# Transposing the normalised attention rows by DMA in place of TensorE

**Trace summary.** The page is one execution under the profiler, slowest core; times in us unless marked ns, Lnnn a source line. Parts: engine busy times, 40 slices in busy tenths (PEclk is TensorE's granted clock), DMA queues, the critical chain, the costliest instruction groups (busy, mean ns, idle before and its releaser), DMA issues.

```text
span 3367.0 us, 40382 instructions; the slowest of 8 cores (3365.1 to 3367.0 us)
## 1 busy us (share of the span) xinstructions
PE 3319.9 (99%) x16048; PEld 1544.3 (46%) x16048; DVE 1404.0 (42%) x1781; ACT 446.3 (13%) x552; POOL 222.0 (7%) x303
## 2 busy tenths in 40 slices
PE   6999999999999999999999999999999999999998
PEld 3555544444444444444444444444444444444443
DVE  1510065455555555555555555555540111110202
ACT  1510034411111111111111111111100010100101
POOL 1000033100000000000000000000000000000000
PEclk9999999999999999999999999999999999999999
DMA  9678463244444444444444444444566495684861
GB/s 159 114 114 122 136 177 142 93 86 85 89 90 90 90 89 88 90 90 90 89 86 85 87 87 88 89 86 88 113 199 244 150 312 195 204 288 163 272 215 51
DMA packets 160872, 440.01 MB, mean 131 GB/s; under 512 B 11760, under 2 KB 102000, under 8 KB 131184
## 3 DMA queue, kind: packets, MB, share of 16 engines
q0 software_dynamic: 40560, 186.80, 30.6%
q1 hardware_dynamic: 117824, 233.86, 20.7%
q10 hardware_dynamic: 2304, 16.78, 1.3%
HBM read 489.95 MB, written 98.57 MB: 175 GB/s over the span
## 4 chain that ended last, share of the span: by engine, by line
PE 97%; DMA 2%; issue 0%; DVE 0%; POOL 0%; ACT 0%; DVEq 0%; ACTq 0%; POOLq 0%
PE lower L397 26%; PE lower L384 26%; PE lower L426 13%; PE upper L426 11%; PE lower L306 7%; PE lower L352 7%; DMA xT<-xT 2%; PE upper L442 2%; PE upper L368 2%; PE lower L212 1%; PE upper L273 1%; PE lower L208 1%; PE upper L338 0%; PE upper L288 0%; DVE Praw L468 0%
## 5 line engine op out<-in xcount | busy, mean ns | idle before, releaser
L397 PE MATMUL lower<-y1t,w3b 128*128 128x512 bf16 x4096 | 925.8, 379 | 0.0
L384 PE MATMUL lower<-y1t,w1b 128*128 128x512 bf16 x4096 | 925.8, 379 | 0.0
L567 DVE TENSOR_TENSOR fly<-fly 128x1024 f32<-128x1024 f32 x512 | 614.5, 1221 | 20.0
L397 PEld LDWEIGHTS lower<-y1t,w3b 128*128 128x128 bf16 x4096 | 400.8, 98 | 483.3
L384 PEld LDWEIGHTS lower<-y1t,w1b 128*128 128x128 bf16 x4096 | 400.7, 98 | 482.8
L426 PE MATMUL lower<-w2h,hd 128*128 128x512 bf16 x2048 | 443.3, 379 | 0.0
L426 PE MATMUL upper<-w2h,hd 128*128 128x512 bf16 x1792 | 387.9, 379 | 0.0
L693 ACT ACTIVATE silu<-lower 128x512 bf16<-128x512 f32 x256 | 152.8, 597 | 1572.6 <-PE lower L384 1572.5
L426 PEld LDWEIGHTS lower<-w2h,hd 128*128 128x128 bf16 x2048 | 200.4, 98 | 241.6
L567 DVE TENSOR_TENSOR fly<-upper,fly 128x1024 f32<-128x1024 f32 x128 | 150.8, 1220 | 307.2 <-ACT fly L701 307.2
L596 DVE TENSOR_TENSOR hstg<-silu,lower 128x512 bf16<-128x512 bf16 x192 | 131.7, 686 | 341.0 <-PE lower L397 341.0
(11 more groups left out here) (68 smaller groups left out, 1212.7 us busy)
## 6 DMA issues: line engine op xcount, KB each, us to landing
w2h<-w2p SPq DMA_DIRECT2D x120, 1024.0 KB, 6.2
w1b<-w1tp POOLq DMA_DIRECT2D x64, 512.0 KB, 6.3
w3b<-w3tp POOLq DMA_DIRECT2D x64, 512.0 KB, 7.0
tin<-w2ch POOLq DMA_DIRECT2D x64, 512.0 KB, 9.5
w2p<-tout SPq DMA_DIRECT2D x64, 512.0 KB, 3.5
hid<-hstg SPq DMA_DIRECT2D x192, 128.0 KB, 1.7
hd<-hid POOLq DMA_DIRECT2D x24, 1024.0 KB, 11.3
xT<-xT POOLq DMA_DIRECT2D x32, 512.0 KB, 15.2
```

The source lines that it names most:

```text
L384: ins = t.matmul(up[n % 2], w1b[hc % 2][:, k * 128:(k + 1) * 128], y1t[:, k * TQ + n * 512:k * TQ + n * 512 + 512], start=(k == 0), stop=( ...
L397: ins = t.matmul(up[2 + n % 2], w3b[hc % 2][:, k * 128:(k + 1) * 128], y1t[:, k * TQ + n * 512:k * TQ + n * 512 + 512], start=(k == 0), st ...
L567: ins = v.tensor_tensor(dst, lo, hi, (ALU.add, ALU.subtract)[op])
```

**Timings so far.**

| | before |
|---|---|
| time, median of 3 runs | 3368.51 us (3368.11 to 3368.6) |
| profiled execution, its own time | 3368.58 us |
| its span, slowest core (others) | 3367.0 us (3365.1 to 3367.0) |
| mean granted TensorE clock | 0.995 to 0.997 |
| TensorE busy | 3319.9 us, 99% |
| VectorE busy | 1404.0 us, 42% |
| ScalarE busy | 446.3 us, 13% |
| GpSimd busy | 222.0 us, 7% |
| TensorE's share of the chain that ended last | 97% |

**Task.**

```python
x = _layernorm(x + _L0_attn_ref(x, Ws, Wa, Wo, bo), axis=-1)     # B, L, D = 4, 4096, 2048
x = _layernorm(x + _L0_ffn_ref(x, W1, W2, W3), axis=-1)

# attention: weights = softmax(causal(x Ws (x Wa)^T / 16)); out = (weights @ x) @ Wo.T + bo
# feed-forward, H = 8192:
up_gate = jnp.einsum('bsd,hd->bsh', x, W1)
up_lin = jnp.einsum('bsd,hd->bsh', x, W3)
hidden = fwht(jax.nn.silu(up_gate) * up_lin)
out = jnp.einsum('bsh,dh->bsd', hidden, W2)
```

**Patch.** TensorE's 16 transposes for each tile and ScalarE's two evictions of them go. SyncE issues one DMA transpose for each tile, from `y1bf` straight to the tile's columns of `y1t`, as soon as ScalarE has written `y1bf` and ahead of the store of the f32 rows on the same queue. ScalarE waits for the transpose of tile j-2 before it writes `y1bf` again. The first feed-forward column waits for the DMA's semaphores where it waited for ScalarE's.

```diff
-        pe_yt, ac_yt = sem("pe_yt"), sem("ac_yt")
+        ld_yt = [sem(f"ld_yt{i}") for i in range(2)]
...
-            def y1_transposes(j):
-                t.wait_ge(ac_yb, j + 1)
-                for h in range(2):
-                    if j >= 1:
-                        t.wait_ge(ac_yt, 2 * j - 1 + h)
-                    for k in range(8):
-                        ins = t.transpose(tp[h][:, k * 128:(k + 1) * 128],
-                                          y1bf[j % 2][:, (8 * h + k) * 128:(8 * h + k + 1) * 128],
-                                          ident_bf[:])
-                    ins.then_inc(pe_yt, 1)
...
                     ins.then_inc(pe_wo, 1)
-                    if n == 3 and j >= 1:
-                        y1_transposes(j - 1)
...
-                else:
-                    t.wait_ge(ac_yt, 32)
...
                     if hc == 0:
-                        t.wait_ge(ac_yt, 8 * n + 8)
+                        for i in range(2):
+                            t.wait_ge(ld_yt[i], 16 * (2 * n + 2))
...
                     ins.then_inc(pe_up3, 1)
-                    if g == 1:
-                        y1_transposes(15)
...
-            def y1_transposed(j):
-                for h in range(2):
-                    s.wait_ge(pe_yt, 2 * j + h + 1)
-                    s.activation(y1t[:].rearrange("p (k q) -> p k q", k=16)[:, 8 * h:8 * h + 8,
-                                                                            j * 128:(j + 1) * 128],
-                                 tp[h].rearrange("p (k q) -> p k q", k=8), AF.Copy).then_inc(ac_yt, 1)
...
             for j in range(NTILE):
-                if j >= 1:
-                    y1_transposed(j - 1)
+                if j >= 2:
+                    s.wait_ge(ld_yt[j % 2], 16 * (j // 2))
                 s.wait_ge(dv_mv, j + 1)
...
-                    if g == 1:
-                        y1_transposed(15)
...
             for j in range(NTILE):
+                s.wait_ge(ac_yb, j + 1)
+                s.dma_start(out=y1t[:].rearrange("p (k q) -> p k q", k=16)[:, :, j * 128:(j + 1) * 128],
+                            in_=y1bf[j % 2][:], transpose=True).then_inc(ld_yt[j % 2], 16)
                 s.wait_ge(ac_n, j + 1)
                 s.dma_start(out=d_y1[j * 128:(j + 1) * 128, :], in_=za[j % 4][:]).then_inc(st_y1[j % 4], 16)
```

**Predicted.** TensorE's gapless chain through the output projection was taken to bound the kernel: 3368.5 - 14.2 us of transposes = 3354.3 us without a lag. Expected 3354.5 us, between 3351 and 3400; faster 0.52, same 0.08, slower 0.40.

**After the run.** The kernel needs nearly the same time, 0.43% less.

The kernel after takes 3354.39 us (median), before 3368.6 us on the same chip: 0.9957 of the time, 95% interval 0.9938 to 0.9977. The medians differ by 14.2 us. In some executions the cores of one die run at a lower granted clock and take longer; the ratios and intervals of this document leave these out (the medians of the others differ by 14.5 us), and lines of the kernel with three transposes are of core 6, on the other die, at a clock of 0.997. The profiled execution of after spans 3352.9 us on its slowest core, core 0, at a mean granted clock of 0.996.

The account below looks back on a forecast made before the run.

Parts of the forecast that it names:

- The main cause: Output projection: TensorE alone sets the time; removing 16 transpose groups of 0.89 us from its gapless chain gains 14.2 us.
- ScalarE's relief: Output projection: two evictions fewer for each tile on ScalarE, which was not on the chain, are worth nothing.
- No lag: SyncE's queue: the DMA transposes fit beside store and load, so the sum stays 3368.5 - 14.2 = 3354.3 us.
- the plain 512 KB copy: SyncE's queue: nearest timed stand-in for a DMA transpose, landing in 3.5 us, which fits the 4.6 us left.
- The test: SyncE's queue: store 4.0 us and load 5.2 us leave 4.6 us of the 13.81 us tile period for the transpose.
- break-even: SyncE's queue: a transpose holding it for 8 us roughly cancels the gain; a still longer one costs more.
- strongest way to slower: SyncE's queue: a transpose holding it about 10 us makes rounds of 19.2 us, kernel about 3391 us; slower overall had 0.40.
- starting point: SyncE's queue: twelve rounds of 19.2 us counted from the first rows at about 434 us, last load in at about 664.

**Why the prediction was right.**

**The main cause.** TensorE has no gaps in the output projection, so every microsecond taken off it there ends up in the total. The 16 groups of 16 transposes held it for 0.89 us each, 14.2 us; the kernel went from 3368.6 to 3354.4 us. With the transposes put back on TensorE alone, unread, and the DMA transposes and ScalarE's relief left in place, the kernel took 3368.8 us: the whole gain was gone. So the gain is TensorE's time and nothing else is needed to explain it. It is luck that the forecast of 3354.5 us and the measurement agree to a tenth of a microsecond: the interval of the ratio allows a gain of 8 to 21 us. What carries the sum is the trace, in which the feed-forward starts earlier by 15 of the 16 groups.

**ScalarE's relief was called worthless, and it was.** With the two evictions for each tile put back on ScalarE alone, as unread copies, the kernel took 3355.0 us. ScalarE's wait for VectorE's statistics in that stage fell from 97.4 to 73.3 us in exchange, and its wait before the bf16 rows from 43.4 to 37.1: the work stands where ScalarE otherwise idles.

**No lag was forecast, and none showed, but the test for it does not hold.** No row timed a DMA transpose, and the forecast used the plain 512 KB copy, 3.5 us from issue to landing; the transposes landed in 3.8 us (median; 10.3 at the most, in the first rounds). That is partly luck, since a transpose fills the engines for about 3.1 us, and 512 KB at the queue's rate before, 370 GB/s, for 1.4 us. The test was that the landing times of store and load leave 4.6 us of a tile's 13.81 us for the transpose. As measured after the change the three add up to 4.7 + 5.9 + 3.8 = 14.4 us, so by that test the queue would fall behind by 0.6 us a tile (too little to cost time by the forecast's own reckoning, whose break-even was a round of 17.2 us); the projection's 1024 matmuls ran 221.01 us without a gap.

**What a transpose takes of the queue.** The hardware queue's share of the 16 engines rose from 34.0% to 53.7% of 250 us for 16 transposes: 3.1 us each, which for 512 KB is about 170 GB/s. The Trainium skill, "DMA: Bandwidth & Descriptors", section "Latency and other measured facts", gives 261 GB/s for a DMA transpose whose middle dimension is not contiguous; an estimate from it is 2.0 us for 512 KB. The traces differ, and the measurement decides. The forecast did not hang on it.

**The danger was mis-sized.** The forecast's strongest way to slower added up landing times to get the queue's round for a tile: with a store of 4.0 us, a load of 5.2 and a transpose that holds the queue for 10, the round is 19.2 us and the kernel takes about 3391 us; at 8 us the gain would be gone. That step failed: the term is the round. With each tile transposed twice by DMA, landing in 5.0 us each, the same sum is 20.7 us, and the kernel took 3354.8 us, no loss at all. With each tile transposed three times SyncE was held for 9.7 us of a round in issuing transposes, close to the 10 us of the forecast, and the round was 15.3 us in place of some 19: the load landed while SyncE was held in issuing the next transpose, so the sum counts that time twice. What makes up the round there is how long SyncE is held in issuing, and the one landing that it waits for, the store's.

That kernel took about 3374 us, some 20 us more than with one transpose for each tile, and here too the limit was reached in another place than forecast: ScalarE waited 122.6 us in all for transposes, the added ones included, to release the two bf16 buffers, while VectorE waited for no residual rows after the first tile's. The added transposes hold these buffers a round longer by themselves, and how much of the 20 us is due to that stays open. The forecast's starting point was early as well: it counted the rounds from about 434 us, but in the kernel before the first bf16 rows were ready at 437.8, which would have put its 3391 us some 4 us higher.

**To carry to other kernels.**

Where TensorE runs without a gap and a data movement is done on it, the gain from moving that to a queue is read straight off the chain of waits: the length of the movement's pieces there, times their number; relief of engines off the chain adds nothing. Whether the queue has room is read from the share of the engines that its transfers fill and from the order of issues and waits on the engine that issues them (how long an issue holds it, which landings it waits for), not from the sum of landing times. Count the slack at every buffer that the new transfers hold, first at the one with the fewest copies.

**What the runs showed of the hardware.**

A DMA transpose costs more of the queue than a plain transfer. Before, the hardware queue moved 31.46 MB in 34.0% of 250 us, about 370 GB/s while filled; a transpose of 512 KB filled the engines for 3.1 to 3.2 us, about 170 GB/s, in about 2,100 packets of some 260 bytes (33,444 packets and 8.65 MB more for 16 transposes, with two stores of 128 KB among them).

SyncE is held while it issues a transpose: 1.32 us at the least and 7.97 us at the most in the kernel after, against 0.33 us for most of its 1 MB transfers. Its queue in after, an early and a late round (start, us, what):

```profile
452.54 7.97 SPq L790 DMA_TRANSPOSE y1t<-y1bf  x1
460.61 0.53 SPq L793 DMA_DIRECT2D y1d<-za  x1
465.56 0.33 SPq L796 DMA_DIRECT2D za<-xq  x1
...
586.33 1.61 SPq L790 DMA_TRANSPOSE y1t<-y1bf  x1
588.52 0.33 SPq L793 DMA_DIRECT2D y1d<-za  x1
592.82 0.33 SPq L796 DMA_DIRECT2D za<-xq  x1
```

The long one was issued 0.4 us after a 1 MB load was, and its hold ended at 460.51, just before GpSimd, which waited for that load, started on its rows:

```profile
460.75 4.54 POOL L741 TENSOR_TENSOR za<-za,bo 128x2048 f32<-128x2048 f32 x1 [18.68 <-DMA za<-xq]
```

In the next two rounds the hold ends as close to the landing (471.43 and 471.74, 483.62 and 483.98); in the third, issued 3.5 us after its load and 1.5 us before GpSimd started, it took 1.32 us. The short one was issued 7.2 us after a load (579.17) whose rows GpSimd had begun on at 585.32. A plain store behind a load in flight was not held so: in the kernel before, one issued at 450.05, 0.8 us after a load, took 0.33 us. That the load ahead of it holds the issue of a transpose is what the rounds with three transposes show as well, but it was not tried by itself, and one hold of 3.11 us (627.58) had no load ahead of it.

One small step of VectorE lasts as long as GpSimd's work beside it. In the kernel after, an elementwise step of 128 x 1 numbers, 0.16 us elsewhere, ends with GpSimd's bias addition (start, us, what):

```profile
471.74 4.51 POOL L741 TENSOR_TENSOR za<-za,bo 128x2048 f32<-128x2048 f32 x1 [6.45 <-DMA za<-xq]
471.76 4.51 DVE L498 TENSOR_TENSOR lns<-lns 128x1 f32<-128x1 f32 x1
```

The same step lasts 3.10 us in the kernel before, from 431.17 to the end of GpSimd's addition there. No run tried the cause.
